# Two attentions and two feed-forward blocks on 8 cores: a new static order of the steps, and filler matmuls in shorter planned waits

### What is the reference?

```python
x = x + tanh(g_xattn[0]) * L0_xattn(layernorm(x), ctx, ...)   # 16 heads of 8, 77 keys
x = x + tanh(g_ffn[0])   * L0_ffn(layernorm(x), ...)          # below
x = x + tanh(g_xattn[1]) * L1_xattn(layernorm(x), ctx, ...)   # 16 heads of 8, 77 keys
x = x + tanh(g_ffn[1])   * L1_ffn(layernorm(x), ...)          # 64 experts, 8 per token, and a shared one

def L0_ffn(inputs, ew, act_w, We, be, Wq, Wk, Wv, Wo, ln_g, ln_b):
    nodes = {-1: inputs}; lind = 0
    for c in range(6):
        nsrc = min(c + 1, 5); snode = c - nsrc
        q = ew[c, 0] * (nodes[c - 1] @ We[lind + nsrc - 1] + be[...])
        k = ew[c, 1] * (nodes[snode] @ We[lind] + be[...])
        v = ew[c, 2] * (nodes[snode + nsrc // 2] @ We[lind + nsrc // 2] + be[...])
        nodes[c] = act_w[c] * mha(q, k, v, Wq[c], Wk[c], Wv[c], Wo[c]) + q   # 8 heads of 16, softmax over 512 keys
        lind += nsrc
    return layernorm(nodes[5]) * ln_g + ln_b
```

### Which lines change?

It counts the DMA queue in the plan as one engine that takes transfers in the order in which they come ready, with a busy time and a landing time for each; it loads the three selector tables as steps of their own; it lowers `WARM_GAP` from 0.6 to 0.36 us and the part of a gap that is left open from 0.25 to 0.1 us; and it has a new seed, new turns, and some 400 new priorities in `LIFT`, so that nearly all engines get another order. Node 3's value products are taken in groups of two tiles instead of four.

```diff
-PVB = {'X': 4, 'F': 4, 'F3': 4, 'F4': 4, 'F5': 2, 'X1': 1}
+PVB = {'X': 4, 'F': 4, 'F3': 2, 'F4': 4, 'F5': 2, 'X1': 1}
...
 def pool(*ops):
-    busy = sum(0.00114 * n + 0.26 for n in ops) + 0.08 * (len(ops) - 1)
+    busy = sum(0.0013 * n + 0.25 for n in ops) + 0.08 * (len(ops) - 1)
     return 'Pool', busy, busy
-def dma(us):
-    return 'DMA', us, us
+DMA_FROM = 8.6
+def dma(busy, us):
+    return 'DMA', busy, us
...
-    work[('kw',) + k], work[('kr',) + k] = [('SP', 1.4, 1.4), dma(2.6 if w > 128 else 1.8)], [('SP', .45, .45), dma(6.0 if w > 128 else 3.0)]
+    work[('kw',) + k], work[('kr',) + k] = [('SP', 1.4, 1.4), dma(2.0, 2.8) if w > 128 else dma(.6, 1.4)], [('SP', .4, .4), dma(4.4, 5.3) if w > 128 else dma(1.3, 2.9)]
-    work['load_f', c] = [('SP', .9, .9), dma(5.0)]
+    work['load_f', c] = [('SP', .9, .9), dma(1.25, 2.9)]
-    work['qw', 'F', c, t], work['qr', 'F', c, t] = [('SP', 1.4, 1.4), dma(1.5)], [('SP', .45, .45), dma(2.8)]
+    work['qw', 'F', c, t], work['qr', 'F', c, t] = [('SP', 1.4, 1.4), dma(.6, 1.35)], [('SP', .4, .4), dma(.8, 2.3)]
-    work['load_moe', j] = [('SP', .45, .45), dma(.9)]
+    work['load_moe', j] = [('SP', .45, .45), dma(.7, 2.9)]
+    work['load_sel', 'K'], work['load_sel', 'Q'], work['load_sel', 'R'] = [('SP', .45, .45), dma(1.5, 3.1)], [('SP', .45, .45), dma(1.5, 3.1)], [('SP', .45, .45), dma(5.0, 6.6)]
...
-WINDOW = 0.08
-SEED, NOISE = 5507, 0.5
+WINDOW = 0.1
+SEED, NOISE = 7735, 0.5
-WARM_GAP, WARM_LEAVE, WARM_EACH, WARM_MOST, WARM_FROM = 0.6, 0.25, 0.25, 16, 10.0
+WARM_GAP, WARM_LEAVE, WARM_EACH, WARM_MOST, WARM_FROM = 0.36, 0.1, 0.25, 16, 10.0
...
-            at = max(when, free.get(engine, 0.0) if engine != 'DMA' else 0.0)
+            at = max(when, free.get(engine, 0.0))
...
-                    if c == 0:
-                        sp.dma_start(SELK, c_selk_f).then_inc(sems['load_selk'], 16)
-                        sp.dma_start(SELQ[:, :, :, :], c_selq_f).then_inc(sems['load_sel_f'], 16)
-                        sp.dma_start(KAFS[MROW:KROWS, :, :, :], c_sel_f).then_inc(sems['load_sel_f'], 16)
+                elif k == 'load_sel':
+                    dst, source = {'K': (SELK, c_selk_f), 'Q': (SELQ[:, :, :, :], c_selq_f), 'R': (KAFS[MROW:KROWS, :, :, :], c_sel_f)}[s_[1]]
+                    sp.dma_start(dst, source).then_inc(sems['load_sel' + s_[1]], 16)
```

More of the change, by code:

```diff
@@ L214, in all_steps @@
     for j in range(24):
-        work['load_moe', j] = [('SP', .45, .45), dma(.9)]
-    work['load_small',], work['load_sel_e',] = [('SP', 2.7, 2.7), dma(2.0)], [('SP', .45, .45), dma(3.0)]
+        work['load_moe', j] = [('SP', .45, .45), dma(.7, 2.9)]
+    work['load_small',], work['load_sel_e',] = [('SP', 3.2, 3.2), dma(2.5, 3.5)], [('SP', .45, .45), dma(2.7, 4.5)]
+    work['load_sel', 'K'], work['load_sel', 'Q'], work['load_sel', 'R'] = [('SP', .45, .45), dma(1.5, 3.1)], [('SP', .45, .45), dma(1.5, 3.1)], [('SP', .45, .45), dma(5.0, 6.6)]
     work['ones',], work['tg',], work['xg',] = [('Pool', 5.0, 5.0)], [act(4)], [dve(128, 128)]
@@ L233, in needs @@
     if k in ('qx', 'qw'):
-        return [query_step(*a[0:3])] + ([('qx',) + a[0:3] + (a[3] - 1,)] if k == 'qx' and a[3] else [])
+        return [query_step(*a[0:3])] + ([('load_sel', 'Q')] if k == 'qx' else []) + ([('qx',) + a[0:3] + (a[3] - 1,)] if k == 'qx' and a[3] else [])
     if k == 'qr':
@@ L256, in needs @@
         made = ('s', kind, c, t, g) if kind == 'X' else ('mT', kind, c, t, g)
-        return [made] + ([('vb' if kind == 'F' else 'xv', c)] if (g, kt) == (0, 0) and c != NN - 1 else [])
+        return [made] + ([('load_sel', 'R')] if kind == 'F' else []) + ([('vb' if kind == 'F' else 'xv', c)] if (g, kt) == (0, 0) and c != NN - 1 else [])
     if k == 'pv':
@@ L277, in needs @@
     if k == 'kx':
-        return [('ks',) + a[0:3]] + ([('kx',) + a[0:3] + (0,)] if a[3] else [])
+        return [('ks',) + a[0:3], ('load_sel', 'K')] + ([('kx',) + a[0:3] + (0,)] if a[3] else [])
     if k in ('ks', 'kw'):
@@ L354 @@
 LOADED = {('ls', 'X0', 0): 3.5, ('ls', 'X0', 1): 6.3, ('ls', 'X0', 2): 6.3, ('ls', 'X0', 3): 6.3, ('kb', 'X', 0, -1): 5.0, ('xT', 'X0', 0): 5.3, ('xv', 0): 8.4, ('tg',): 8.6, ('xb', 0, 0): 7.0,
-          ('load_f', 0): 7.5, ('prep', 0): 12.0, ('prepb', 0): 12.0, ('xv', 1): 12.0, ('kb', 'X', 1, -1): 12.0}
+          ('load_f', 0): 6.7, ('load_sel', 'K'): 6.7, ('load_sel', 'Q'): 6.7, ('load_sel', 'R'): 6.7, ('prep', 0): 12.0, ('prepb', 0): 12.0, ('xv', 1): 12.0, ('kb', 'X', 1, -1): 12.0}
 TURNS = [
[3 rows of a table removed]
[3 rows of a table added]
 ]
@@ L364 @@
 LIFT = {
[14 rows of a table removed]
-    'prep': -4.0, 'prep 1': -3.5, 'prep 3': 0.4, 'prep 4': -0.1, 'prep F0': 0.4, 'prep F4': 3.4, 'prep F5': -0.9, 'prepb': 27.3, 'prepb 1': 1.7,
[16 rows of a table removed]
-}
-WINDOW = 0.08
-SEED, NOISE = 5507, 0.5
[13 rows of a table added]
+    'prep 4': -4.7, 'prep F0': 2.0, 'prep F2': 1.7, 'prep F3': 2.0, 'prep F4': 1.5, 'prepb': 18.1, 'prepb 0': -0.8, 'prepb 1': -8.2, 'prepb 2': 8.7,
[15 rows of a table added]
+}
+WINDOW = 0.1
+SEED, NOISE = 7735, 0.5
 OPENING, FIRST_GAP, FIRST_EACH = 4, 5.2, 0.5
-WARM_GAP, WARM_LEAVE, WARM_EACH, WARM_MOST, WARM_FROM = 0.6, 0.25, 0.25, 16, 10.0
+WARM_GAP, WARM_LEAVE, WARM_EACH, WARM_MOST, WARM_FROM = 0.36, 0.1, 0.25, 16, 10.0
 def schedule():
@@ L439, in schedule @@
         way[s_] += NOISE * chance.random_sample()
-    ends, starts, order, free, idle, tiled = {}, {}, {}, {}, {}, [False, False]
+    ends, starts, order, free, idle, tiled = {}, {}, {}, {'DMA': DMA_FROM}, {}, [False, False]
     ring_uses, bank_free, in_bank = {}, [None] * NBANK, {}
@@ L466, in schedule @@
         first = min(jobs)[0]
-        at, _, s_, i = min((j for j in jobs if j[0] <= first + WINDOW), key=lambda j: (-9 if j[3] and j[2][0] in MISC + SCORES[1:] else turn[j[2]] + lift(j[2]), j[1], j[0], str(j[2])))
+        at, _, s_, i = min((j for j in jobs if j[0] <= first + WINDOW), key=lambda j: (ready[j[2:]], 0) if engine == 'DMA' else (-9 if j[3] and j[2][0] in MISC + SCORES[1:] else turn[j[2]] + lift(j[2]), j[1], j[0], str(j[2])))
         del ready[s_, i]
@@ L714, in flamingo @@
         OT = BANK[7]
-        names = ['load_x', 'load_own', 'load_q', 'load_q1', 'load_k', 'load_k1', 'load_o', 'load_selk', 'load_idb', 'load_m', 'load_ln', 'load_sel_f', 'load_sel_e', 'ones', 'filler_set', 'xg_ready', 'x_final', 'ready', 'dve_step', 'pool_step', 'tg_ready',
+        names = ['load_x', 'load_own', 'load_q', 'load_q1', 'load_k', 'load_k1', 'load_o', 'load_selK', 'load_selQ', 'load_selR', 'load_idb', 'load_m', 'load_ln', 'load_sel_e', 'ones', 'filler_set', 'xg_ready', 'x_final', 'ready', 'dve_step', 'pool_step', 'tg_ready',
                  'log_done', 'sig_done', 'gu_written', 'silu_done', 'h_done', 'w_ready', 'wt_written', 'wt_copied', 'wb_written', 'ht_done',
@@ L811, in emit @@
                     if g == 0:
-                        pe.wait_ge(sems['load_sel_f'], 32)
+                        pe.wait_ge(sems['load_selQ'], 16)
                         W('q_split_' + splitter(made), made)
@@ L821, in emit @@
                     if g == 0:
-                        pe.wait_ge(sems['load_selk'], 16)
+                        pe.wait_ge(sems['load_selK'], 16)
                         W('k_split_' + splitter(('ks',) + s_[1:4]), ('ks',) + s_[1:4])
@@ L863, in emit @@
                     else:
-                        pe.wait_ge(sems['load_sel_f'], 32)
+                        pe.wait_ge(sems['load_selR'], 16)
                         mt = ('mT', kind, c, t, g)
```

### What did one profiled run look like?

How to read it: one execution, slowest core, us unless ns; L and a number is a source line. 1 busy time by engine, 2 the same in 40 slices (tenths; PEclk the granted TensorE clock), 3 DMA queues, 4 the chain that set the end, 5 groups by cost and what they waited for, 6 DMA issues and landing times. The chain is left out here.

```text
span 254.9 us, 7373 instructions; the slowest of 8 cores (244.4 to 254.9 us)
## 1 busy us (share of the span) xinstructions
PE 225.8 (89%) x2748; PEld 180.4 (71%) x2748; DVE 160.7 (63%) x431; ACT 144.3 (57%) x304; POOL 58.1 (23%) x104
## 2 busy tenths in 40 slices
PE   6996999987999994999996998979998888879996
PEld 5684788985887761766765875676776775569995
DVE  4794578879994392749961299918478145255372
ACT  3373575335998724586885757857777704342300
POOL 4123035835126225301700245000000020000000
PEclk9999799999999998699997999979999999979999
DMA  5899106654683775855378024740150000000000
GB/s 145 157 214 261 45 9 131 145 137 125 201 220 79 197 162 131 268 131 163 131 127 221 20 68 134 182 142 3 15 237 3 3 0 0 3 0 3 1 3 10
DMA packets 25746, 26.92 MB, mean 106 GB/s; under 512 B 14056, under 2 KB 19816, under 8 KB 25096
## 3 DMA queue, kind: packets, MB, share of 16 engines
q1 hardware_dynamic: 25600, 26.32, 39.7%
q10 hardware_dynamic: 112, 0.13, 0.2%
HBM read 19.89 MB, written 6.55 MB: 104 GB/s over the span
## 5 line engine op out<-in xcount | busy, mean ns | idle before, releaser
L1262 DVE TENSOR_REDUCE nm<-bank 128x1 f32<-128x512 f32 x88 | 55.3, 683 | 19.1 <-PE bank L844 19.0
L1113 ACT ACTIVATE pt<-bank 128x512 f32<-128x512 f32 x112 | 59.3, 606 | 5.6 <-PE bank L870 4.7
L870 PE MATMUL bank<-qaf,kaf 104*128 104x128 bf16 x480 | 38.2, 231 | 4.3 <-issue 2.5
L870 PEld LDWEIGHTS bank<-qaf,kaf 104*128 104x128 bf16 x480 | 32.1, 104 | 11.2 <-issue 7.3
L844 PE MATMUL bank<-kaf,qaf 96*128 96x512 bf16 x88 | 26.7, 402 | 4.8 <-issue 4.5
L888 PE MATMUL bank<-pt,vf 128*32 128x128 f32 x896 | 30.6, 276 | 0.2 <-issue 0.2
L888 PEld LDWEIGHTS bank<-pt,vf 128*32 128x32 f32 x896 | 22.8, 110 | 4.9 <-issue 1.7
L1415 POOL TENSOR_TENSOR rstd<-ve,neghalf 128x1 f32<-128x1 f32 x11 | 6.5, 589 | 78.3 <-DVE ve L1168 63.6
L1096 ACT ACTIVATE qaf<-bank 8x512 bf16<-8x512 bf16 x30 | 17.7, 590 | 10.2 <-PE bank L856 9.7
L1265 DVE TENSOR_REDUCE ft<-bank 128x4 f32<-128x512 f32 x32 | 20.3, 682 | 1.5 <-PE bank L850 1.5
L1288 DVE RECIPROCAL rec<-bank 128x8 f32<-128x8 f32 (+1 forms) x20 | 4.4, 218 | 24.6 <-PE bank L895 24.4
(11 more groups left out here) (166 smaller groups left out, 428.2 us busy)
## 6 DMA issues: line engine op xcount, KB each, us to landing
kaf<-k_parts SPq DMA_DIRECT2D x5, 768.0 KB, 7.4
edge<-in_f_edges SPq DMA_DIRECT2D x6, 384.0 KB, 12.4
qaf<-q_parts SPq DMA_DIRECT2D x11, 192.0 KB, 3.3
wg<-in_moe_gate SPq DMA_DIRECT2D x8, 256.0 KB, 5.5
wu<-in_moe_up SPq DMA_DIRECT2D x8, 256.0 KB, 7.3
edge<-in_moe_down SPq DMA_DIRECT2D x8, 256.0 KB, 5.9
k_parts<-kp SPq DMA_DIRECT2D x5, 384.0 KB, 3.2
k_parts<-kp SPq DMA_DIRECT2D x5, 256.0 KB, 4.1
```

Source lines behind the costliest of these rows:

```text
L870: last = pe.matmul(bank[:, P * r:P * r + P], kk[0:KROWS, h, P * kt:P * kt + P], q[0:KROWS, h, :], start=True, stop=True)
L1113: act.activation(pt(s_)[:, :, :], bank[:, :].rearrange("p (a t) -> p a t", a=4), ACT.Exp, scale=float(DH[kind]) ** -0.5).then_inc(sems['ex ...
L1262: dve.tensor_reduce(m[:, h:h + 1], bank[:], AX.X, ALU.max, negate=True).then_inc(sems[read(s_)], 1)
```

### How fast was the old version?

| what | measured |
|---|---|
| time, median of 3 | 255.93 us |
| the profiled execution | 256.65 us; span of its slowest core (core 3) 254.9 us |
| spans of the 8 cores | 244.4 to 254.9 us |
| busy on core 3: PE, VectorE, ScalarE, GpSimd | 225.8, 160.7, 144.3, 58.1 us |
| DMA queue of SyncE | 39.7% of 16 engines' span |
| longest wait of PE for a transfer | 2.2 us (weights of a node) |

### What was predicted before the run?

TensorE was taken to bound the middle of the kernel, busy 225.85 of 254.9 us on the slowest core. 255.9 - 5 (clock) - 3 (idle time) + 3 (added fillers) = 251 us, range 243.5 to 259.5 us.

### What happened to the run time?

Faster: a run takes 4.6% less time than it did.

The kernel takes 244.72 us (median of 4 runs, 244.08 to 245.86) against 256.47 us before (4 runs, the three of the table above and one more); the ratio is 0.9542, with a 95% interval of 0.9474 to 0.9609, so it is faster by 4.6%. Ratios, and means over several runs, leave out disturbed executions, which take longer, some of them at a lower clock on one half of the chip; of the kernel with the queue's order made anew only two of six executions remain (244.91 and 246.04 us), so it has no interval.

What follows compares the result with a forecast made beforehand.

Steps and rivals of the forecast that it cites:

- The clock, forecast -5 us: In the middle, 100 to 175 us, fillers should bring core 3 (0.960) near core 6's clock (0.979), -5 us.
- The waits, forecast -3 us of the 29 us of idle time: TensorE on the slowest core: the plan that knows the queue takes perhaps 3 of 29.0 us of idle time.
- The fillers, forecast +3 us: Some 35 more fillers, 10.6 us of TensorE work, mostly in real waits; overrun and plan-only gaps cost about 3 us.
- The way to a slower time: Planned waits misplaced: 10.6 us of fillers delay work, clock gives 2.5 us; 264 us; chance of slower by over 1% 0.28.

### Why the prediction's direction was right and its size wrong

The forecast was 251 us, 4.9 us less than before; 11.7 us less came. It was a sum of three terms: 5 us back from the clock, 3 us less idle time, and 3 us more for added fillers. The last two were to cancel. That is the step that failed: on the slowest cores idle time and fillers together gave 5.9 us, and the queue of transfers, which the forecast took for a small part, was the source.

**The clock, forecast -5 us.** The size was right, the cause was not. The forecast said that fillers in the middle would bring the slowest core's clock from 0.960 to 0.979. It did reach 0.979, which is 5.1 us less lost to the clock. But with the new order and the old fillers, hardly any of them in the middle, the mean clock of the cores was already 0.989 (three runs), where it was 0.969 before and 0.994 with the new fillers (four runs). So most of it came without them, which makes the right size luck in part. The clock goes with the holes in which TensorE stands still for about 2 us and more. On the slowest core before, stretches of 5 us show the pair (after the length, the busy us of the engines, TensorE first; the last three columns are the granted clock, the DMA share and GB/s):

```profile
95.00:100.00 5.00, 1.25 (x7) 0.43 (x6) 0.33 (x2) 2.47 (x5) 1.81 (x5) 0.99 0.63 147
100.00:105.00 5.00, 5.00 (x24) 2.67 (x25) 4.34 (x8) 1.60 (x4) 4.17 (x4) 0.50 0.73 192
105.00:110.00 5.00, 4.79 (x97) 4.02 (x95) 1.76 (x5) 4.33 (x9) 0.00 (x0) 0.83 0.60 198
130.00:135.00 5.00, 4.83 (x111) 3.38 (x100) 3.10 (x10) 4.20 (x10) 0.00 (x0) 1.00 0.92 198
135.00:140.00 5.00, 2.62 (x20) 2.51 (x20) 0.38 (x2) 2.20 (x6) 0.00 (x0) 0.75 0.82 199
140.00:145.00 5.00, 5.00 (x99) 4.47 (x97) 1.49 (x5) 3.72 (x8) 0.87 (x3) 0.91 0.01 5
```

TensorE is busy for 1.25 us of one stretch, and the next, full of work, runs at 0.50, the lower of its two levels, 1.2 GHz; with the one after it, 3.35 us of full-speed time are lost (5 x 0.50 + 5 x 0.17), nearly as much as the 3.75 us of idle time themselves, which are two holes of 1.9 us one after the other. The single hole of 2.5 us at 134.8 us costs 1.7 us more in the same way (5 x 0.25 + 5 x 0.09). Not every hole does: on core 1 one of 2.3 us at 130.8 us is followed by a clock of 1.00. The Trainium skill, page "TensorE: Matmul & The Clock Gate", section "HAM oscillation", describes a kernel whose clock falls in each wait for a transfer, so that the next work starts slow; this trace agrees for the two holes from 96.0 us on, with 0.50 after them.

**The waits, forecast -3 us of the 29 us of idle time.** This is the step that failed most. Idle time on the slowest core fell from 29.0 to 16.6 us, and still by 5.9 us when the added fillers are counted as idle time. The cause was one that the forecast had put down as small, its 3 us a guess that no row gave: the order of the DMA queue. In TensorE's own waits a transfer is named with 2.2 us at most; the queue's price stood elsewhere. On ScalarE, in the kernel before:

```profile
ACT qx L1077 <- DMA q_parts<-qp: 4.1, 1, 4.1
```

ScalarE waits for a staging buffer whose content is still in the queue, and TensorE, which waits for ScalarE, stands still behind it (1.9 us at 96.0 us). The queue's own timeline shows what stood ahead of those three small writes:

```profile
86.76 0.57 SPq L1467 DMA_DIRECT2D identh<-in_c_ident_h  x1
87.38 1.45 SPq L1525 DMA_DIRECT2D kaf<-k_parts  x1
89.26 0.33 SPq L1482 DMA_DIRECT2D wg<-in_moe_gate  x1
89.71 0.38 SPq L1494 DMA_DIRECT2D q_parts<-qp  x1
90.14 1.21 SPq L1496 DMA_DIRECT2D q_parts<-qp  x1
91.39 0.79 SPq L1497 DMA_DIRECT2D q_parts<-qp  x1
97.45 0.33 SPq L1505 DMA_DIRECT2D qaf<-q_parts  x1
```

Behind a key read of 768 KB and an expert load, the query parts are issued at 89.7 to 92.2 us, and the read of them can start at 97.45 only. This wait is on all eight cores before (1.1 to 4.7 us), on none after.

The larger part of the price is called "issue" in the list of waits, time for which the profile names no releaser. It stands ahead of two groups of products before, and is gone from both on the slowest core after:

```profile
L844 PE MATMUL bank<-kaf,qaf 96*128 96x512 bf16 x88 | 26.7, 402 | 4.8 <-issue 4.5
L870 PE MATMUL bank<-qaf,kaf 104*128 104x128 bf16 x480 | 38.2, 231 | 4.3 <-issue 2.5
...
L846 PE MATMUL bank<-kaf,qaf 96*128 96x512 bf16 x88 | 25.9, 381 | 1.0 <-ACT qaf L1086 0.6
L872 PE MATMUL bank<-qaf,kaf 104*128 104x128 bf16 x480 | 34.2, 219 | 1.8 <-ACT qaf L1098 1.2
```

The times of the transfers say what both waited for. The first group needs the query parts: its hole from 98.16 to 100.00 us ends when the read issued at 97.45 us has landed, at 99.91 us, and on all eight cores TensorE goes on 0.09 us after that landing, out of holes of 1.2 to 2.0 us. It is a wait for the queue that the list doesn't name.

The other kind waits for its own instructions. One such hole lies inside a group of four products that have no wait between them (TensorE's timeline before, idle time and releaser in brackets):

```profile
133.98 0.39 PE L870 MATMUL bank<-qaf,kaf 104*128 104x128 bf16 x4
134.31 0.41 PE L895 MATMUL bank<-q_consts,ots 128*128 128x128 f32 x2
134.56 0.28 PE L870 MATMUL bank<-qaf,kaf 104*128 104x128 bf16 x2
137.38 0.33 PE L870 MATMUL bank<-qaf,kaf 104*128 104x128 bf16 x2 [2.54 <-issue]
137.51 0.45 PE L900 MATMUL bank<-q_consts,ctx 128*128 128x128 f32 x1
```

It is at this instruction on all eight cores, 1.4 to 4.5 us long. On each of them a packet of 16 KB on the profile's instruction queue lands 1.2 to 1.6 us before the stopped product runs; here it is under way from 134.69 to 135.77 us, while the DMA engines are 0.92 busy (130 to 135 us), and the product runs at 137.38 us. The queue belongs to TensorE's stream: its last packet starts at product 2682 or 2683 of 2748 on every core. The packet for this place starts at product 1483 to 1494 before, and TensorE stops at 1494 (counted from 0). With the queue's order made anew it starts at 1411 to 1466, and no core stands still here for more than 0.6 us. With only 3 of the 24 experts' loads it came by product 1419 on three cores, which ran through, and at 1475 or later on five, which stood for 1.2 to 2.8 us. The Trainium skill, page "Runtime: NRT & Kernel Launch", section "Instruction fetch mechanics", says that an engine's sequencer fetches its instructions in blocks of 16 KiB over a DMA queue of its own, mostly hidden. The trace agrees on the size, with 23 packets and 0.38 MB, 16.5 KB each; at this place the fetch was not hidden, with holes of 1.4 to 4.5 us.

With TensorE's order as before and the queue's order alone made anew, the same instructions run through (its slowest core; the lines are 3 higher):

```profile
129.32 0.39 PE L873 MATMUL bank<-qaf,kaf 104*128 104x128 bf16 x4
129.66 0.41 PE L898 MATMUL bank<-q_consts,ots 128*128 128x128 f32 x2
129.90 0.39 PE L873 MATMUL bank<-qaf,kaf 104*128 104x128 bf16 x4
130.15 0.30 PE L903 MATMUL bank<-q_consts,ctx 128*128 128x128 f32 x1
```

**The fillers, forecast +3 us.** The forecast guessed 35 more, and that some would delay work. There are 19 more, and no delay shows: the mean span of the eight cores is 239.9 us with them (four runs) and 241.0 us with the old fillers (three runs), so they gave about 1.1 us instead of costing 3. In the two profiles their 6.4 us stand against 3.8 us less of idle time and 2.8 us less of other busy time (means of the cores).

The way to a slower time, fillers in waits that do not come, did not happen. On the slowest cores the clock gave 5.1 us and idle time and fillers together 5.9 us of the 12.1 us; the 1.1 us that remain are other busy time of TensorE that the mean clocks do not explain.

**The main cause.** The gain is the order of the DMA queue, through holes that are gone and the clock that follows from them. Means of the eight cores in the profiles (holes: TensorE's idle times of 0.7 us or more between 60 and 205 us, summed from the timelines):

| kernel | time, us | mean span, us | clock | idle, us | holes, us | fillers, us |
|---|---|---|---|---|---|---|
| before | 256.47 | 249.6 | 0.974 | 26.6 | 8.3 | 10.6 |
| after, the whole change | 244.72 | 240.4 | 0.993 | 17.2 | 1.1 | 17.2 |
| new order, old fillers | 246.49 | 240.6 | 0.992 | 21.0 | 2.1 | 10.7 |
| old order, queue made anew | 245.5 | 241.2 | 0.987 | 21.1 | 1.1 | 10.8 |

With the compute engines' order left as it was, and the queue's order alone made anew, the kernel took 245.5 us (two runs) where the kernel before took 255.7 (six): 10.2 us less on the slowest core and 7.6 us in the mean span, holes down from 8.3 to 1.1 us, the clock up from 0.974 to 0.987. The new order of all engines with the old fillers has the same mean span, 241.0 against 241.2 us. Of the 8.3 us of holes before, 2.6 us end 0.1 us after a read of query parts has landed, and 3.2 us end 1.2 to 1.7 us after an instruction packet; with the queue made anew the first are 0.6 us, and no hole of 0.7 us or more is left of the second.

Moving the experts' loads behind everything else in the old order gave 253.0 us (1.1%), leaving 21 of the 24 out gave 251.9 us (1.1%): those loads are a part. Which of the other transfers that were moved, key reads, small tables or queries, carries the rest was not separated. The new fillers gave the old order 0.6% (254.56 us), and what they add to the new one (246.49 against 244.72 us) lies within the intervals. Counting the queue in the plan does not do it by itself: with the old priorities it made 268.85 us.

What stays open: with two runs and no interval for the queue alone, a part of 1 us or so for the new order of the compute engines can't be told from none. And why the instruction packet comes late is argued only: that it waits behind bulk transfers fits the DMA engines' 0.92 and the runs with other queues, but the trace does not show when the packet was asked for.

### What carries over to other kernels?

Look for a queue's price behind the engines that feed the bottleneck, and in the "issue" time of the bottleneck itself: in its own list of waits a late transfer may not be named at all. Lay such a hole beside the landings of the transfers and beside the packets of the instruction queue; here that named 5.8 of 8.3 us. Before planning the compute engines anew, try the queue's order alone: small transfers on the critical way ahead of bulk ones, and the bulk spread rather than in one lump at the end. Count a hole of 2 us nearly twice where the clock falls after it (3.75 us of holes cost 3.35 us more here); and don't credit fillers with a clock that comes from holes that are gone.

### What did the runs show that was not expected?

TensorE can stand still for 1.4 to 4.5 us within a run of products that wait for nothing, at the same instruction on all eight cores, because a packet of its own instructions has just landed or is still on its way; another order of the data transfers takes that hole away. In the old order, with the experts' loads bunched behind the last query read, a hole of 0.8 to 3.8 us came up in another group without waits and ended between 171 and 181 us, on all eight cores, again 1.3 to 1.6 us after such a packet had landed. Leaving out 5.4 MB of loads (21 x 256 KB) helped the old order less (251.9 us) than keeping them all and ordering the queue well (245.5 us).
